# Reordering the seams and the last tiles of a quantum-style recommendation tower: weights of the last tile moved to free buffers, GpSimd given six of VectorE's operations

**Profiler page.** How to read it: one execution, slowest core, us unless ns; L and a number is a source line. 1 busy time by engine, 2 the same in 40 slices (tenths; PEclk the granted TensorE clock), 3 DMA queues, 4 the chain that set the end, 5 groups by cost and what they waited for, 6 DMA issues and landing times.

```text
span 2891.8 us, 33369 instructions
## 1 busy us (share of the span) xinstructions
PE 2843.7 (98%) x11856; PEld 2192.7 (76%) x11856; DVE 1788.1 (62%) x2619; ACT 1170.4 (40%) x1808; POOL 31.8 (1%) x42
## 2 busy tenths in 40 slices
PE   8999999999999999999999999999999999999988
PEld 7888878888888888887888888888875555666645
DVE  5655653456434564443426777788776878778884
ACT  4434433344323443253335555555543222333332
POOL 0000000000000000000030000000000000000000
PEclk9999999999999999999999999999999999999999
DMA  7962235522344223467882322232257788888897
GB/s 291 381 221 90 102 110 177 170 95 102 117 152 133 92 102 125 151 217 247 287 329 70 117 78 83 100 104 103 102 203 288 274 333 315 318 330 316 317 361 289
DMA packets 186584, 563.37 MB, mean 195 GB/s; under 512 B 13424, under 2 KB 87280, under 8 KB 137072
## 3 DMA queue, kind: packets, MB, share of 16 engines
q1 hardware_dynamic: 117008, 526.79, 50.1%
q10 hardware_dynamic: 68448, 35.14, 4.1%
q0 software_dynamic: 1024, 0.07, 0.0%
HBM read 452.37 MB, written 109.58 MB: 194 GB/s over the span
## 4 chain that ended last, share of the span: by engine, by line
PE 90%; DVE 4%; DMA 3%; ACT 3%; issue 1%; SPq 0%; ACTq 0%; DVEq 0%
PE bank L826 47%; PE bank L1905 11%; PE bank L1836 11%; PE bank L1852 5%; PE bank L1928 5%; PE bank L1865 4%; PE bank L1989 2%; ACT k_st L1120 1%; DMA ring_f<-wf 1%; PE bank L2047 1%; PE bank L1879 1%; DMA w_raw<-w2r 1%; PE bank L787 1%; DVE work L1418 1%; PE bank L1807 1%
## 5 line engine op out<-in xcount | busy, mean ns | idle before, releaser
L643 DVE TENSOR_TENSOR w_lo<-w_raw,w_hi 128x512 fp32r<-128x512 f32 x536 | 363.7, 690 | 691.4 <-ACT w_hi L498 690.3
L498 ACT CAST w_hi<-w_raw 128x512 fp32r<-128x512 f32 x536 | 324.3, 617 | 410.0 <-PE bank L826 167.6
L826 PE MATMUL bank<-h_hi,w_hi 128*128 128x512 f32 x1024 | 402.7, 393 | 4.5 <-DVE w_lo L643 4.2
L826 PE MATMUL bank<-h_lo,w_hi 128*128 128x512 f32 x1024 | 399.6, 390 | 0.0
L826 PE MATMUL bank<-h_hi,w_lo 128*128 128x512 f32 x1024 | 399.5, 390 | 0.0
L826 PE MATMUL bank<-x_hi,w_hi 128*128 128x512 f32 x992 | 386.4, 390 | 1.1 <-DVE w_lo L643 0.9
L826 PE MATMUL bank<-x_hi,w_lo 128*128 128x512 f32 x992 | 385.9, 389 | 0.0
L826 PE MATMUL bank<-x_lo,w_hi 128*128 128x512 f32 x992 | 385.9, 389 | 0.0
L1836 PE MATMUL bank<-s_in,w_qk 128*128 128x512 f32 x1536 | 368.1, 395 | 0.0
L1905 PE MATMUL bank<-ring_f,a_t 128*128 128x512 f32 x768 | 337.0, 592 | 0.3 <-DMA ring_f<-wf 0.3
L1836 PEld LDWEIGHTS bank<-s_in,w_qk 128*128 128x128 f32 x1536 | 285.8, 188 | 58.1
(11 more groups left out here) (209 smaller groups left out, 3371.2 us busy)
## 6 DMA issues: line engine op xcount, KB each, us to landing
ring_f<-wf SPq DMA_DIRECT2D x80, 1024.0 KB, 6.8
ring_r<-wmeas SPq DMA_DIRECT2D x48, 1024.0 KB, 5.4
w_raw<-w1i SPq DMA_DIRECT2D x32, 1024.0 KB, 4.8
w_raw<-w2r SPq DMA_DIRECT2D x32, 1024.0 KB, 5.4
s<-stage ACTq DMA_DIRECT2D x128, 256.0 KB, 4.5
w_raw<-w2i SPq DMA_DIRECT2D x32, 1024.0 KB, 5.8
s_in<-s SPq DMA_DIRECT2D x32, 1024.0 KB, 7.5
o<-o_stage SPq DMA_DIRECT2D x64, 512.0 KB, 3.0
```

Source lines behind the costliest of these rows:

```text
L498: act.copy(w_hi[:, q, :], w_raw[:, slot, q * QC:(q + 1) * QC]).then_inc(wh_ready, 1)
L643: dve.tensor_tensor(w_lo[:, q, :], w_raw[:, slot, q * QC:(q + 1) * QC], w_hi[:, q, :], ALU.subtract).then_inc(wl_ready, 1)
L826: mm = pe.matmul(out, a_, b_, start=(kt == 0 and k == 0), stop=(kt == KT - 1 and k == 2))
```

**Starting point.**

| | before |
|---|---|
| median of 3 runs | 2895.96 us (2894.76 to 2896.77) |
| profiled execution | 2893.59 us, its span 2891.8 us |
| PE busy | 2843.7 us (98%) |
| DVE busy | 1788.1 us (62%) |
| ACT busy | 1170.4 us (40%) |
| POOL busy | 31.8 us (1%) |
| DMA | 563.37 MB, mean 195 GB/s |
| chain that ended last | PE 90%, DVE 4%, DMA 3%, ACT 3% |

**Task.**

```python
sr = enc(er_W1, ..., er_W2, er_b2); si = enc(ei_W1, ..., ei_W2, ei_b2)     # x: 1024 x 2048 -> 4 x 512
...                                                                        # complex attention, Wo_r / Wo_i
R = einsum('bnd,ned->bne', attn_r, int_Wr) - einsum('bnd,ned->bne', attn_i, int_Wi)
I = einsum('bnd,ned->bne', attn_r, int_Wi) + einsum('bnd,ned->bne', attn_i, int_Wr)
phase = arctan2(Ii * Rj - Ri * Ij, Ri * Rj + Ii * Ij)
f = cos(phase) * strength[..., None]
sup_r = einsum('bijd,bjd->bd', f, R); sup_i = einsum('bijd,bjd->bd', f, I)
norm = sqrt(sum(sup_r**2 + sup_i**2, -1) + 1e-08); sup_r /= norm; sup_i /= norm
mr = sup_r @ Mr.T - sup_i @ Mi.T; mi = sup_r @ Mi.T + sup_i @ Mr.T
z = gelu(ln(sqrt(mr**2 + mi**2) @ post_W.T + post_b))
h = relu(concat([z, r_x], 1) @ W_top1 + b_top1); h = relu(h @ W_top2 + b_top2)
y = h @ W_top3
```

**Modification.** It has these parts. At the start PE does 20 matmuls of ones. At the seam to tile 1 the first output product goes to banks 4 to 7 in place of 0 to 3, and the norm of tile 0 is computed one step later. For tile 7, five units of late x are resident in place of two: they go to a_late and to the buffers in which tile 6's x lay, three of them once tile 6's last unit is used, and SyncE waits for these three to land before it goes on; tile 7's x is loaded later, behind tile 6's last unit in the ring. The sum of squares is split in halves, the three sums of zero flags and the three products of sines of the second half are given to GpSimd, three of tile 7's diagonal products, those with ones, are done ahead of the post layer of tile 6, transposes and copies change places, and the table of square roots is loaded ahead.

```diff
...
 LATE_UNITS = {NT - 2: ((), ((0, 0), (0, 1), (1, 0), (1, 1), (2, 0), (2, 1)), (), ((3, 0), (3, 1))),
-              NT - 1: (((1, 0),), ((2, 0), (0, 0)), ((0, 1),), ((3, 0), (2, 1), (3, 1)), ((1, 1),))}
-STAY = {(NT - 1, 1, 0): 1, (NT - 1, 2, 0): 2}
+              NT - 1: (((1, 0),), ((2, 0), (1, 1), (2, 1)), ((0, 1),), ((3, 0), (0, 0)), ((3, 1),))}
+
+
+STAY = {(NT - 1, 1, 0): (1, 80), (NT - 1, 2, 0): (2, 128), (NT - 1, 1, 1): (3, 128), (NT - 1, 2, 1): (4, 128),
+        (NT - 1, 3, 0): (0, 144)}
...
+WARM = 20
...
             pe.wait_ge(consts, 2)
+
+            for k in range(WARM):
+                pe.matmul(mean_bank[:, 0:P], ones[:, :], ones[:, :], start=True, stop=True)
             for ph in PHASES:
                 ln, merge_of = ph.get("ln"), ph.get("merge")
 
...
+        yy_last = a_t[:, 2].rearrange("p k d -> p (k d)")[:, 0:6 * CH].rearrange("p (j d) -> p j d", j=6)
+
+        def stay_place(at):
+            return a_late[:, at, :] if at < 3 else wo[0][at - 3][:, :]
+
+        def out_bank(i, part, mt):
+
+            return bank[4 + mt] if (i, part) == (1, 0) else bank[mt]
 
...
 
+            def load_stay(count):
+                for (_, m, z), (at, there) in STAY.items():
+                    if there == count:
+                        sp.dma_start(stay_place(at), dram["wtx_words"][m, z]).then_inc(late_x_loaded, 16)
+
             def load_unit(k):
                 i, kind, a, b = BLEND[k]
                 if (i, kind, a, b) == (NT + 1, "meas", 0, 0):
 
+                    sp.wait_ge(late_x_loaded, 32)
+                    for z in range(2):
+                        sp.dma_start(wo[1][z][:, :], dram["late_x"][1, z]).then_inc(late_x_loaded, 16)
                     sp.wait_ge(S["int_done"], N * NT)
-                    for (_, m, z), at in STAY.items():
-                        sp.dma_start(a_late[:, at, :], dram["wtx_words"][m, z]).then_inc(late_x_loaded, 16)
+                    load_stay(80)
+                if (i, kind, a, b) == (NT + 1, "meas", 2, 1):
+
+                    sp.wait_ge(late_x_loaded, 80)
+                    sp.wait_ge(S["tx_done"], 8)
+                    sp.wait_ge(S["xx_made"], 2)
+                    load_stay(128)
+                    sp.wait_ge(late_x_loaded, 128)
+                    sp.wait_ge(S["pair_w_made"], 4)
+                    load_stay(144)
                 if k < RING:
                     sp.wait_ge(S["proj_done"], FILLS * (NT - 1) + 16)
...
                     sp.wait_ge(S["o_done"], 8 * NT)
-                    for t in range(LATE):
-                        for z in range(2):
-                            sp.dma_start(wo[t][z][:, :], dram["late_x"][t, z]).then_inc(late_x_loaded, 16)
+                    for z in range(2):
+                        sp.dma_start(wo[0][z][:, :], dram["late_x"][0, z]).then_inc(late_x_loaded, 16)
...
+            pool.wait_ge(S["mask_made"], NT)
+            pool.wait_ge(S["sup_made"], 2 * (NT - 1))
+            for f, k, apart in PAIRS:
+                pool.tensor_tensor(pair_zero[:, f:f + k, :], zero[:, 0:k, :], zero[:, apart:apart + k, :],
+                                   ALU.add).then_inc(S["yy_made"], 1)
+            pool.wait_ge(S["sines_made"], 1)
+            pool.wait_ge(S["int_done"], N * NT)
+            sin = pa[:, :].rearrange("p (n d) -> p n d", n=N)
+            for f, k, apart in PAIRS:
+                pool.tensor_tensor(yy_last[:, f:f + k, :], sin[:, 0:k, CH:2 * CH], sin[:, apart:apart + k, CH:2 * CH],
+                                   ALU.mult).then_inc(S["yy_made"], 1)
...
-                act.activation(a_t[:, part, mt, :], bank[j % 4][:, :], ACT.Identity,
+                act.activation(a_t[:, part, mt, :], out_bank(i, part, mt)[:, :], ACT.Identity,
...
+                if t == NT - 1:
+
+                    act.activation(small[:, 5:6], eps2[:, :], ACT.Sqrt)
                 act.wait_ge(S["meas_parts"], t + 1)
                 act.activation(tb[:, :], tb[:, :], ACT.Square).then_inc(S["meas_sq"], 1)
+                if t == NT - 1:
+                    act.wait_ge(S["meas_parts"], t + 2)
                 act.activation(ta[:, :], ta[:, :], ACT.Square).then_inc(S["meas_sq"], 1)
...
                 if i == NT + 1:
+                    sup_real(NT - 1)
                     tail_h1_t(NT - 2)
-                    sup_real(NT - 1)
...
+                if t == NT - 1:
+                    dve.tensor_tensor(tb[:, :], ta[:, :], bank[5][:, :], ALU.subtract).then_inc(S["meas_parts"], 1)
+                    dve.wait_ge(S["meas_parts"], t + 1)
+                else:
+                    a = c.step(dve.tensor_tensor(tb[:, :], ta[:, :], bank[5][:, :], ALU.subtract))
+                    c.wait(a)
...
+                if t == NT - 1:
+                    dve.wait_ge(S["squared"], N * t + 2)
+                    c.step(dve.scalar_tensor_tensor(t0[:, 0:2 * D], t0[:, 0:2 * D], TINY, t1[:, 0:2 * D], ALU.max, ALU.add))
+                    dve.wait_ge(S["squared"], N * t + N)
+                    dve.scalar_tensor_tensor(t0[:, 2 * D:4 * D], t0[:, 2 * D:4 * D], TINY, t1[:, 2 * D:4 * D], ALU.max,
+                                             ALU.add).then_inc(S["n2_ready"], 1)
+                    return
...
+                if t == NT - 1:
+                    return
...
+                    if t == NT - 1:
+                        c.wait(c.k)
+                        dve.sem_inc(S["sines_made"], 1)
...
                 c.wait(c.k)
                 c.step(dve.tensor_tensor(xx, xx, pair_zero[:, :, cs], ALU.add))
 
-            def pairs_last(e):
+            def pairs_last(e, between=None):
 
                 cs = slice(e * CH, (e + 1) * CH)
                 x = xx_last[e].rearrange("p (j d) -> p j d", j=6)
-                pair_cosines(NT - 1, e, x)
+                if e:
+                    for f, k, apart in PAIRS:
+                        a = c.step(dve.tensor_tensor(x[:, f:f + k, :], cos[:, 0:k, cs], cos[:, apart:apart + k, cs],
+                                                     ALU.mult))
+                    between()
+                    dve.wait_ge(S["yy_made"], 6)
+                    c.wait(a)
+                    a = c.step(dve.tensor_tensor(x, x, yy_last, ALU.add))
+                    c.wait(a)
+                else:
+                    pair_cosines(NT - 1, e, x)
+                    dve.wait_ge(S["yy_made"], 3)
                 dve.tensor_tensor(x, x, pair_zero[:, :, cs], ALU.add).then_inc(S["xx_made"], 1)
 
...
                     turned(NT - 1, 7)
                 if over:
                     superpose(i - 1, 1)
+                if i > 1:
                     norm(i - 1)
                 cross(i, 3)
                 parts(i, 3)
+                if i == 1:
+                    norm(i - 1)
 
             t = NT - 1
...
             phases(t, 2)
             tail_amp_sq(t - 1)
             pairs_last(0)
-            tail_mean(t - 1)
-            pairs_last(1)
+            pairs_last(1, lambda: tail_mean(t - 1))
             tail_z(t - 1)
             superpose_last(0)
...
                 w = wo[part][e][:, :].rearrange("p (j k c) -> p j k c", j=2, k=2).bitcast(F32R)
-                if e == 0 and part:
+                if (i, part, e) == (1, 0, 0):
+                    pe.wait_ge(S["t_copied"], TURNED * NT)
+                elif (i, part, e) == (1, 1, 0):
+                    pe.wait_ge(S["ri_ready"], N * i)
+                elif e == 0 and part:
                     pe.wait_ge(S["a_ready"], 8 * i + DT)
...
-                            mm = pe.matmul(bank[mt][:, :], w[:, a_, half, mt * P:(mt + 1) * P], o[:, b_, half, :],
+                            mm = pe.matmul(out_bank(i, part, mt)[:, :], w[:, a_, half, mt * P:(mt + 1) * P], o[:, b_, half, :],
...
             def weigh_last(e, pairs):
 
                 x = xx_last[e].rearrange("p (j d) -> p j d", j=6)
-                pe.wait_ge(S["diag_made"], 1 + N * N)
                 pe.wait_ge(S["xx_made"], e + 1)
-                pe.wait_ge(S["ri_ready"], N * NT)
                 if (e, pairs[0]) == (1, 1):
                     pe.wait_ge(S["w_free"], 1)
                 for pair in pairs:
                     for j in (2 * pair, 2 * pair + 1):
                         out = bank[w_banks[e][pair]][:, j % 2 * CH:(j % 2 + 1) * CH]
-                        for i in range(N):
-                            f = ones_last if i == j else x[:, PAIR_AT[(min(i, j), max(i, j))], :]
-                            mm = pe.matmul(out, diag_last[:, i, j, :], f, start=i == 0, stop=i == N - 1)
+                        own = j % 2 or (e, pair) == (1, 1)
+                        others = [i for i in range(N) if i != j]
+                        if own:
+                            pe.matmul(out, diag_last[:, j, j, :], ones_last, start=True, stop=False)
+                        for i in others:
+                            mm = pe.matmul(out, diag_last[:, i, j, :], x[:, PAIR_AT[(min(i, j), max(i, j))], :],
+                                           start=False, stop=i == others[-1])
```

(37 more changed lines are left out.)

**After the run.** Run time stayed within half a per cent, down by 0.31%.

The changed kernel takes 2886.88 us (median of 7 runs, 2882.78 to 2889.88), the kernel before 2895.05 us in the same measurement (7 runs, 2892.11 to 2898.62): 8.2 us less by the medians; the ratio, which is estimated from all the runs of a measurement and so is not quite that of the two medians, is 0.9969 with a 95% interval of 0.9959 to 0.9978. That lies in the predicted range and close to the predicted 2889.0 us. The profiled execution took 2882.78 us with a span of 2880.7 us. Of all the runs here one is slow, 3192.14 us at a mean granted clock of 0.851 with the seam alone; it is left out of that kernel's ratio, and without it that kernel's median is 2890.03 us in place of 2890.20.

What follows compares the result with a forecast made beforehand. TensorE, busy for 98% of the span, was taken as the bound, so only its idle stretches could be won; 0.5 (start) + 2.3 (seam) + 4.2 (end) = 7 us gave 2889.0 us, range 2885.0 to 2893.5.

Steps and rivals of the forecast that it cites:

- its largest term: At the end, tile 7's top layer waits on its weights; three more resident units fill idle transfers: 4.2 us.
- The seam: At the blend's start, other banks let tile 1's output product start without two VectorE waits of 4.0 us: 2.3 us won.
- The start: While TensorE waits 7.7 us for x, matmuls of ones at best spare part of a slow first few matmuls: 0.5 us.
- The end: At tiles 6 and 7 the transfers bind; three more resident units fill their hole and waits before the measurements shrink: 4.2 us.
- the 7.5 us of 3 MB: Near the kernel's end, 3 MB go into the transfer hole instead of behind it, at some 0.4 MB per us.
- 5 for 2 MB of x: Near the kernel's end, 2 MB of x, loaded earlier before, now lie ahead of the hole: 5 us back.
- 1 for an earlier measurement: Near the kernel's end, tile 6's measurement starts about 1 us earlier.
- the way to a slower kernel that the forecast named: Last measurement weights, queued behind units SyncE waits for, land after 2861 us; tile 7's measurement stalls some 10 us: 2902 us.
- GpSimd's six operations: They relieve VectorE where TensorE doesn't wait for it, and are worth nothing by themselves.

**Why the total was near and the terms were not.**

The forecast of 2889.0 us (7 us faster) met 2886.9 us (8.2 us faster), but its largest term was wrong, and two others came out larger than forecast; that the total was near is luck. The main cause of the gain is the seam between the first two tiles of the blend, the third part of the kernel: with that part of the change alone the kernel took 2890.2 us beside 2894.05, 3.9 us less, and the blend's length fell from 628.4 to 624.1 us.

- **The seam, forecast 2.3 us, measured 3.9.** There the first output product of tile 1 went to free banks and the norm of tile 0 was computed one step later. The step said that VectorE stays as full as it was, so that a part of the gain returns as a longer wait at the next tile. It did not. (The times alone, 2.0 to 7.5 us, don't exclude 2.3; the waits decide.) PE's waits for VectorE there fell from 4.0 to 0.9 us, those for ScalarE's copies of the output product from 1.3 to 0.4 us, and no later wait grew. The second wait (2.53 us, ahead of tile 2) shrank to 0.91 us as well, since the norm, two operations of 0.69 us and some small ones, no longer stood ahead of the operations that this wait is for. The other term left out was the ScalarE wait: free banks spare that one too. In all 4.0 us of waits went.
- **The start, twenty matmuls of ones while TensorE waits for the first split of x, forecast 0.5 us, measured 2.0** (2892.07 beside 2894.05; the interval reaches from 4.6 us faster to 0.6 us slower). The mechanism was as told: the first matmuls on x run at the full clock. Some seven matmuls that followed each other by 0.42 us came 0.24 us apart, and part of it went into waits of 0.4 to 0.9 us for the next split of x. That gives 0.3 to 1 us; that the blend begins 3 us earlier on average with the matmuls of ones than without isn't explained by it, and the profiles scatter by some 5 us there among the five kernels that have them.
- **The end, the last two tiles, forecast 4.2 us, measured none.** With the changes of the end alone the kernel took 2894.8 us beside 2894.05. This is the step that failed. It counted on a stretch of ten microseconds in which the weight transfers stood nearly still: three more weight units of 1 MB go there and no longer hold up the last top layer. The stretch was read rightly, and its 7 us of idle transfers fell to about 3.2. TensorE's waits that were there before fell by 7.2 us, more than was forecast. But three new waits took 6.5 us of that back, and the forecast had no price for them: 2.68 us for the last measurement weights, 2.67 us for VectorE's pair sums, 1.13 us for VectorE's superposition of tile 7. (Nor is the 4.2 a sum of priced terms: the 7.5 us of 3 MB, less 5 for 2 MB of x, and 1 for an earlier measurement are 3.5, and the rest was left without a figure.) The first of the three comes from SyncE's queue, which is one line: the units put into the hole stand ahead of the last measurement weights, and SyncE issues nothing for 16.9 us until they have landed, so that TensorE gets these weights at 2853 us, 2.7 us after it wanted them. That is the way to a slower kernel that the forecast named, with 2.7 us in place of the stall of 10 it gave (its 2902 us are 13 above its 2889, and 3 of them have no source).

  The cost moves and doesn't go: where those weights were queued ahead of the units, TensorE waited 2.6 us for the top and post weights instead; where the pairs went back to VectorE, the wait for the measurement weights grew to 7.5 us; with both, there was one of 3.1 us for the top weights that now stood first behind SyncE's stop. From the transposes of tile 6's superposition to the top layer of tile 7, TensorE took 90.3, 89.4, 89.3 and 89.1 us in these four (the whole change first), against 89.7 to 91.1 in the three kernels that have the old end, and in the second and the fourth the rest behind it was about 1 us longer.
- **GpSimd's six operations, forecast as worth nothing, were worth nothing.** The reason given, that TensorE does not wait for VectorE there, held before the change and not after it: the six slow VectorE by 6.1 us over five operations to spare it 4.0 (1.90 us of flags and 0.95 + 0.68 + 0.42 = 2.05 us of sines), and make a wait of 2.67 us for TensorE. With the six back on VectorE that wait was gone and the one for the measurement weights was 4.9 us longer: the kernel took 2887.8 us, no less.

The three parts measured alone come to 2.0 + 3.9 - 0.7 = 5.2 us by the medians, the whole to 8.2. Each has an interval of some 2.7 us to either side, so this is no sign of a further term, but it isn't closed by these runs either. Nor was it tried to take SyncE's wait for the three resident units out of its line. In the whole change, and in the kernel with the measurement weights first and the pairs on VectorE, the transfers stood idle for some 3 us at this stop and TensorE then waited about as long (2.7 and 3.1 us) for the unit behind it. So whether a queue without this stop would give the end its 4 us, or the transfers bind it even so, stays open.

**What to carry to other kernels.**

A hole in the transfers is worth only as much as the last chain is released earlier; when units are moved into it, list what stands behind them in the same queue and when PE wants each, and price every stop of the queue that the move brings with it. A wait for the engine behind a shared bank was worth its whole length here (4.0 us of waits, 3.9 us of time), as the bank could be swapped and the work ahead of the released operation moved; the row of the next wait told which of the two was needed. When two profiles differ by more than the medians do, cut them at landmarks (the first row of a stage in each) and set several kernels side by side: here a difference of 3 us at one place was an execution's own.

**What the runs showed of the hardware.**

- VectorE's operations on two operands from SBUF slow down beside GpSimd's: a product of 128x2048 took 4.23 us beside it and 2.28 without, an addition of 128x512 took 2.38 us in place of 0.69. The Trainium skill, page "SBUF — State Buffer", section "Who interferes with whom", says that a VectorE instruction with two SBUF inputs contends with a GpSimd instruction that reads SBUF. The traces agree, in both of the stretches in which GpSimd worked. The two seem to take turns there by whole operations: GpSimd's smallest sum of flags, of 128x512, took 3.21 us, longer than the one of 128x1536 (3.11), and the product of 128x2048 ended 2.1 us after the sum of 128x1024 that ran when it began, about what it takes alone. This is read from the times; no run tested it.
- GpSimd took 8.84 us for the bf16 sums of flags that VectorE did in 1.90 us (4.7 times as long), and 4.94 us for the sines that VectorE did in 2.05 us (2.4 times); both times hold what it lost beside VectorE. The first of each three began with VectorE at rest: 3.11 us in place of 0.96 for the sum of 128x1536 (3.2 times), and 1.85 in place of 0.95 for the product of 128x768 (1.9 times). The Trainium skill, page "GPSIMD Engine Reference", section "3.1 Elementwise — side-by-side cycle accounting", gives 1.96 times for a float32 addition; the first product of sines, float32 as well, agrees with that, and the bf16 sum comes out above it.
- After the same stop of PE at about 1320 us (2.85 to 3.61 us), the granted clock was at its lower level, 1.2 GHz, for a longer or a shorter stretch or not at all: the mean of 18 us there is 0.81 in one profile, 0.91 in six and 1.00 in one, with no change of the code near it.
